# Gate columns of the in-projection in a load of their own, and products of zeros ahead of the first work of TensorE

## The diff under test

`front_w` loses the 256 gate columns. They come in a tensor of their own, `gate_in_w`, from SyncE's queue behind its half of `front_w`. `latent_w` moves from there to a place behind the loads of experts 0 and 1, and `low_w` and `w_o_t` move with it. TensorE multiplies ten times zeros of 512 columns as soon as VectorE's first memset is done, and once zeros of 256 columns behind the two turned tiles. It waits for the gate columns just ahead of their products.

```diff
-        w_in_s = field(front_s, 2 * DI)
+        w_in_s = field(front_s, DI)
...
             sp.dma_start(X[0:P // 2, :, :], x[0:P // 2]).then_inc(s_x, 16)
             sp.dma_start(front_s[0:P // 2, :], front_w[0:P // 2]).then_inc(s_front, 16)
-            sp.dma_start(latent_s[:, :], latent_w).then_inc(s_aw, 16)
+            sp.dma_start(w_gate_s[:, :], gate_in_w).then_inc(s_gw, 16)
             sp.dma_start(mamba_s[:, :], mamba_w).then_inc(s_mw, 16)
-            for dst, src in ((low_s, low_w), (w_o_s, w_o_t)):
-                sp.dma_start(dst[:, :], src).then_inc(s_aw, 16)
...
             expert(0)
             expert(1)
+            for dst, src in ((latent_s, latent_w), (low_s, low_w), (w_o_s, w_o_t)):
+                sp.dma_start(dst[:, :], src).then_inc(s_aw, 16)
             sp.wait_ge(s_ab, 1)
...
-            def keep_clock(n, bank):
+            def keep_clock(n, bank, cols=512):
 
                 for _ in range(n):
-                    pe.matmul(PS[:, bank, :], still[:, 0:P], still[:, :], start=True, stop=True)
+                    pe.matmul(PS[:, bank, 0:cols], still[:, 0:P], still[:, 0:cols], start=True, stop=True)
 
             def mamba_pe():
+                pe.wait_ge(s_zero, 1)
+                keep_clock(10, 7)
                 pe.wait_ge(s_ident, 1)
                 for c in range(C):
                     pe.wait_ge(s_xn, c + 1)
                     pe.transpose(PS[:, c, 0:P], xn[:, c, :], eye).then_inc(s_xn_ps, 1)
+                keep_clock(1, 7, 256)
                 pe.wait_ge(s_front, 2 * 16)
...
+                pe.wait_ge(s_gw, 16)
                 for c in range(C):
                     first = TAPS - 1 + c * P
-                    mm = pe.matmul(PS[:, 4, c * DI:(c + 1) * DI], xn_t[:, first:first + P], w_in_s[:, DI:2 * DI],
+                    mm = pe.matmul(PS[:, 4, c * DI:(c + 1) * DI], xn_t[:, first:first + P], w_gate_s[:, :],
                                    start=True, stop=True)
                 mm.then_inc(s_z_ps, 1)
```

More of the change, by code:

```diff
@@ L28, with hybrid_kernel @@
 MASKED = -1e30
-def hybrid_kernel(nc, x, front_w, mamba_w, moe_w, latent_w, low_w, w_o_t, out):
+def hybrid_kernel(nc, x, front_w, gate_in_w, mamba_w, moe_w, latent_w, low_w, w_o_t, out):
     C, D = x.shape[1], x.shape[2]
@@ L85, in hybrid_kernel @@
         front_s = sb("front_s", [P, front_w.shape[1]])
+        w_gate_s = sb("w_gate_s", [P, DI])
         mamba_s = sb("mamba_s", [P, mamba_w.shape[1]])
@@ L187, in hybrid_kernel @@
         attn.close()
-        s_x = sem("s_x"); s_front = sem("s_front"); s_mw = sem("s_mw"); s_aw = sem("s_aw"); s_out = sem("s_out")
+        s_x = sem("s_x"); s_front = sem("s_front"); s_gw = sem("s_gw"); s_mw = sem("s_mw"); s_aw = sem("s_aw"); s_out = sem("s_out")
         s_raw = [sem(f"s_raw{k}") for k in range(1 + NE)]
@@ L1512 @@
     shared = dict(
-        front_w=np.concatenate([a["in_proj_w"].T, on_partitions(a["conv_w"].reshape(-1, a["conv_w"].shape[-1])),
+        front_w=np.concatenate([a["in_proj_w"].T[:, :a["in_proj_w"].shape[0] // 2], on_partitions(a["conv_w"].reshape(-1, a["conv_w"].shape[-1])),
                                 on_partitions(a["conv_b"].reshape(-1, 1)),
                                 on_partitions(np.repeat(a["D"], a["in_proj_w"].shape[0] // 2 // len(a["D"])).reshape(-1, 1))], axis=1),
+        gate_in_w=a["in_proj_w"].T[:, a["in_proj_w"].shape[0] // 2:],
         mamba_w=np.concatenate([on_partitions(a["dt_w"].T), on_partitions(a["B_w"].T), on_partitions(a["C_w"].T),
@@ L1529 @@
     args = [nc.dram_tensor(k, in_maps[0][k].shape, F32, kind="ExternalInput").ap()
-            for k in ("x", "front_w", "mamba_w", "moe_w", "latent_w", "low_w", "w_o_t")]
+            for k in ("x", "front_w", "gate_in_w", "mamba_w", "moe_w", "latent_w", "low_w", "w_o_t")]
     o = nc.dram_tensor("out", in_maps[0]["x"].shape, F32, kind="ExternalOutput").ap()
```

## The program it belongs to

```python
x = x + mamba(_layernorm(x), ...)      # in_proj 128 -> 512, conv of 4 taps, scan over 256 rows
x = x + ffn(_layernorm(x), ...)        # shared expert + top 2 of 8
x = x + attention(_layernorm(x), ...)  # 16 heads of 8, latent projections
x = x + ffn(_layernorm(x), ...)

def mamba(hidden, ...):
    x, z = split(hidden @ in_proj_w.T, 2)        # z: the gate columns, 256 of 512
    x = silu(conv1d(x, conv_w) + conv_b)         # per channel, causal
    dt = softplus(x @ dt_w.T + dt_b)
    ...                                          # scan with x, dt, B, C
    y = layernorm(y) * silu(z)
    return y @ out_proj_w.T
```

## The kernel as it stood

| what | value |
|---|---|
| time, median of 3 | 117.56 us |
| span of the profiled execution, slowest core (core 0) | 116.5 us |
| its spans on the eight cores, 0 to 7 | 116.5, 113.3, 116.2, 114.3, 115.5, 116.0, 114.3, 115.5 us |
| mean granted TensorE clock, every core | 1.000 |
| busy share of core 0: TensorE, VectorE, ScalarE, GpSimd | 90%, 68%, 69%, 40% |
| `front_s<-front_w`, from issue to landing, core 0 | 131 KB in 3.4 us (SyncE's queue), 131 KB in 5.6 us (ScalarE's) |
| `mamba_s<-mamba_w`, from issue to landing, core 0 | 662 KB in 6.9 us |

### Its profile

The page is one execution under the profiler, slowest core; times in us unless marked ns, Lnnn a source line. Parts: engine busy times, 40 slices in busy tenths (PEclk is TensorE's granted clock), DMA queues, the critical chain, the costliest instruction groups (busy, mean ns, idle before and its releaser), DMA issues.

```text
span 116.5 us, 2334 instructions; the slowest of 8 cores (113.3 to 116.5 us)
## 1 busy us (share of the span) xinstructions
PE 105.2 (90%) x817; PEld 88.4 (76%) x817; DVE 79.5 (68%) x225; ACT 79.8 (69%) x178; POOL 46.3 (40%) x70
## 2 busy tenths in 40 slices
PE   0259989999999999999999879999989999999992
PEld 0147868977799999999854546667549999999991
DVE  2528069977568645999765689872583895897781
ACT  2540577666889999999435895777178897777720
POOL 6259307999401889999300176444000000000000
PEclk9999999999999999999999999999999999999999
DMA  2998006668273082000000000000000005400001
GB/s 49 135 246 307 1 0 196 196 220 238 82 214 128 15 267 87 0 8 0 0 0 0 0 3 0 6 0 0 6 0 0 0 3 176 193 0 0 0 0 45
DMA packets 2939, 8.20 MB, mean 70 GB/s; under 512 B 592, under 2 KB 1008, under 8 KB 2928
## 3 DMA queue, kind: packets, MB, share of 16 engines
q1 hardware_dynamic: 2624, 7.80, 21.9%
q10 hardware_dynamic: 304, 0.27, 1.2%
HBM read 7.91 MB, written 0.15 MB: 69 GB/s over the span
## 4 chain that ended last, share of the span: by engine, by line
PE 77%; DVE 7%; ACT 5%; DMA 5%; issue 2%; DVEq 1%; ACTq 1%; POOL 0%
PE PS L862 8%; PE PS L896 8%; PE PS L867 7%; PE PS L897 7%; PE PS L898 7%; PE PS L863 7%; DMA front_s<-front_w 5%; PE PS L712 3%; PE PS L965 3%; PE PS L1069 3%; PE PS L1050 2%; PE PS L1040 2%; PE PS L1015 1%; PE PS L732 1%; PE PS L694 1%
## 5 line engine op out<-in xcount | busy, mean ns | idle before, releaser
L1305 DVE TENSOR_TENSOR h_lo<-PS,h_hi 128x512 fp32r<-128x512 f32 x34 | 23.2, 686 | 10.2 <-ACT PS L563 9.8
L345 POOL TENSOR_TENSOR w_lo<-raw,w_hi 128x512 fp32r<-128x512 f32 x18 | 22.9, 1291 | 13.5 <-ACT w_hi L490 13.5
L562 ACT ACTIVATE h_hi<-PS 128x512 fp32r<-128x512 f32 (+1 forms) x38 | 22.6, 595 | 4.6 <-PE PS L867 4.6
L563 ACT ACTIVATE PS<-PS 128x512 f32<-128x512 f32 x34 | 21.1, 619 | 0.0
L862 PE MATMUL PS<-XH,w_hi 128*128 128x256 f32 x72 | 20.4, 284 | 0.5 <-DVE XH L1297 0.4
L896 PE MATMUL PS<-h_hi,w_hi 128*128 128x256 f32 x72 | 20.4, 283 | 0.0
L867 PE MATMUL PS<-XL,w_hi 128*128 128x256 f32 x72 | 20.3, 282 | 0.0
L897 PE MATMUL PS<-h_hi,w_lo 128*128 128x256 f32 x72 | 20.1, 280 | 0.0
L898 PE MATMUL PS<-h_lo,w_hi 128*128 128x256 f32 x72 | 20.1, 279 | 0.0
L863 PE MATMUL PS<-XH,w_lo 128*128 128x256 f32 x72 | 20.0, 279 | 0.0
L862 PEld LDWEIGHTS PS<-XH,w_hi 128*128 128x128 f32 x72 | 13.5, 188 | 0.8 <-DVE XH L1297 0.8
(11 more groups left out here) (232 smaller groups left out, 200.8 us busy)
## 6 DMA issues: line engine op xcount, KB each, us to landing
raw<-moe_w SPq DMA_DIRECT2D x9, 512.0 KB, 4.5
gates_b<-gates_d SPq DMA_DIRECT2D x2, 768.0 KB, 5.2
mamba_s<-mamba_w SPq DMA_DIRECT2D x1, 662.0 KB, 6.9
gates_b<-gates_d SPq DMA_DIRECT2D x2, 256.0 KB, 3.6
front_s<-front_w SPq DMA_DIRECT2D x1, 131.0 KB, 3.4
front_s<-front_w ACTq DMA_DIRECT2D x1, 131.0 KB, 5.6
X<-x SPq DMA_DIRECT2D x1, 64.0 KB, 2.3
X<-x ACTq DMA_DIRECT2D x1, 64.0 KB, 2.8
```

Of the source, the lines that this page charges most:

```text
L345: pool.tensor_tensor(w_lo[:, k, part, :], raw[:, k, part, :], w_hi[:, k, part, :].bitcast(F32), ALU.subtract).then_inc(s_w_lo, 1)
L562: act.activation(h_hi[:, n % RING, cols], PS[:, n % RING, cols], ACT.Silu)
L563: act.activation(whole(n, cols), PS[:, n % RING, cols], ACT.Silu).then_inc(m_hi[m], 1)
L1305: dve.tensor_tensor(h_lo[:, n % RING, cols], whole(n, cols), h_hi[:, n % RING, cols].bitcast(F32), ALU.subtract).then_inc(m_lo[m], 1)
```

## Forecast, written ahead of the run

The prediction took the first 14 us as bound by front weights and half-speed TensorE. An earlier gate's Silu gains 3.6 us, late large weights cost some 0.6, so about 3.1 off 117.56 gives 114.4 us, between 113.5 and 115.7.

## On the chip

The edit cost 7.9% of the run time.

The change makes the kernel slower: 126.79 us (median of 4 runs, 126.75 to 127.59) against 117.54 us (median of 4, 117.37 to 118.06), a ratio of 1.079 with a 95% interval of 1.071 to 1.087. The forecast was 114.4 us.

The account below looks back on a forecast made before the run.

Parts of the forecast that it names:

- The front weights land at 5 to 6 us: Front load: each half falls from 131 to about 66 KB, landing at 5 to 6 us, against 7.03 on core 0.
- The zeros bring TensorE to full speed near 5 us: TensorE before the taps: zeros run from about 1.2 us, clock up near 5 us; core 0's turned rows perhaps 0.3 us later.
- The gate's Silu starts at 10.1 us instead of 13.69: Gate's Silu on core 0, behind taps and convolution: starts at 10.1 us instead of 13.69, a gain of 3.6 us.
- Two terms of the sum: Core 0: tap passes 7.3 to 9.1 us; VectorE's half of the convolution ends at 9.6, gate's Silu starts at 10.1.
- A core that gets the large weights late gains 0.6 us less: Large weights behind the gate's Silu cap the gain: on core 6 they reach GpSimd's copy at 10.48 us; some 0.6 us less.
- The slowest core gains 3.1 us, and nothing later takes it back: Whole kernel, slowest core: 117.56 less 3.1 gives 114.4 us, kept to the end as core 1's lead of 3.17 us was.
- the return to the lower clock while TensorE waits for weights: Rival at the front-weight wait: zeros only delay turned rows, 117.9 us; no own chance, within 0.5% 0.06, slower 0.04.

## Afterwards

### Why the prediction was wrong: the clock that the forecast took for granted

**The main cause.** The changed kernel is slower in the measured comparison because TensorE's granted clock fell to 0.81 between 11 and 12 us and stayed there to the end, on all eight cores of the profiled execution; before the change it was 1.000 on all of them. At that clock a core takes 124.3 to 125.0 us. In one of the four executions of the changed kernel in this same comparison two neighbouring cores kept 1.000. They took 113.3 and 112.9 us, and the other six 124.6 to 125.1 us. In later sessions, too, the cores of the changed kernel that kept 1.000 took 112.8 to 114.2 us. So the clock costs some 11 us, and what the change gains cannot pay for it. In the profile the cost is spread over everything that TensorE does. The median duration of the first product of the experts' up-projection is 303 ns instead of 278, its weight load takes 220 ns instead of 188, and in the 10 us from 100 us on the slowest core starts 78 products where before it started 88. The one transfer in its chain of waits, that of the large weights, has ended at 9.9 us, before the clock falls.

**Where the time went, on the slowest core of each profile.** VectorE begins the first gated rows at 24.54 us before (core 0) and at 22.59 us after (core 1), a lead of 1.95 us. In the sessions without the early drop the changed kernel reached that point at 20.5 to 21.7 us on every core. On core 0 it takes 11.33 us from its first B or C product to that point with the drop (10.70 to 22.03 us) and 10.04 us without it (10.70 to 20.74 us), so the drop had by then eaten 1.3 us of the lead. From there to the end it is 91.9 us before and 102.4 us after, 10.5 us more. Together the span grows by 8.5 us, and the time by 9.25.

**Step by step.**

- *The front weights land at 5 to 6 us.* They did: the half on ScalarE's queue was issued at 1.42 us and took 4.2 us, so it landed at 5.6 us on the slowest core, against 7.03 us before. It took 3.5 to 4.3 us on the eight cores.
- *The zeros bring TensorE to full speed near 5 us.* They did, in time for the tap passes but not on every core near 5 us. The ten products of zeros took 3.6 to 3.9 us on four cores; on the other four they took 4.45 us, with 0.43 us from one to the next throughout, so full speed came there only after 5.5 us. The eight tap passes then took 1.97 us on every core, against 2.36 to 3.75 us before. With the loads changed and the zeros left out, they took up to 3.75 us again.
- *The gate's Silu starts at 10.1 us instead of 13.69.* It started at 9.88 us on that core, and at 10.34 us at the latest on any. Two terms of the sum were off and partly cancelled: the tap passes began at 7.01 us, not 7.3, and from the end of VectorE's half of the convolution to the gate's Silu it took 0.67 us (before the change 0.95 us on core 1), where the forecast left 0.5.
- *A core that gets the large weights late gains 0.6 us less.* One did: its B and C products began at 11.28 us, 0.58 us after those of core 0, whose tap passes had begun within 0.02 us of its own. (3.6 less 0.6 is 3.0 us; the forecast wrote 3.1.)
- *The slowest core gains 3.1 us, and nothing later takes it back, as the lead of the fastest core before was kept.* This step failed. That lead was read from cores that all had a clock of 1.000, and the forecast took for granted that the changed kernel would be given the same. It listed the return to the lower clock while TensorE waits for weights as the way to a loss, with 117.9 us, and never a drop under load. As a sum for cores whose clock does not fall it was sound. Up to the gated rows the slowest core gained 2.9 us or more where the clock held (21.66 us at the latest against 24.54), and the cores of the changed kernel that kept 1.000 to the end have spans of 112.8 to 114.2 us against 116.5 us of the slowest core before. In three later sessions, in which both kernels lost some time to a later drop, the change took 118.00 against 120.24 us, 117.11 against 120.02 and 119.80 against 121.39, so 1.6 to 2.9 us less; the 1.6 us are not clear of the scatter.

**Which part gains what.** Where the clock does not fall early, the zeros alone took 119.02 against 121.07 us in one session, 118.50 against 120.24 in the next and 117.39 against 120.02 in a third; the loads alone 120.47 against 121.07 and 119.35 against 120.24. The zeros are worth 1.7 to 2.6 us, the loads 0.6 to 0.9, of which the 0.6 is not clear of the scatter. At the start of the gated rows, before any clock had fallen, the slowest core of each profile stood at 22.0 to 22.1 us with the zeros alone, at 22.9 to 23.0 us with the loads alone and at 21.4 to 21.7 us with both, against 24.54 us before in the comparison.

**What is shown and what is not.** That the clock made the loss is shown: the duration of a product and the count of products per stretch agree, and in one and the same execution the two cores that kept 1.000 were more than 11 us shorter than the other six. What made it fall is not. It falls between 11.0 and 12.0 us, about when the first loads end, on seven cores within the B and C products and on core 1 in the eight products just ahead of them, 0.3 us before its B and C products begin. On core 1 they still moved 301 GB/s in the microsecond before, on core 7 only 11 GB/s from 11.0 to 11.5 us, and there it fell at 12.0 us. The change also draws the cores together: these products begin at 10.58 to 11.28 us on all eight cores, against 11.35 to 14.41 us before. This would fit a limit on what the cores draw at once, which no run here measures. But in three other sessions the same kernel ran the same schedule to within a few tenths of a microsecond (these products began at 10.50 to 11.63 us), and the clock held for nearly 30 us longer. In the comparison itself two cores were once spared. So the schedule alone does not bring the early drop, and what else it takes, the chip or something that changes from one execution to the next, is open. In none of the four later sessions did it come, and in none did the kernel before keep 1.000 on all eight cores, as it had in the comparison. So no run tells whether the zeros, the cores being close together, or the loads behind them set it off. Putting the expert loads off was meant to tell the last apart. It could not, as the clock never fell early in its session; the kernel took 122.84 against 121.07 us, 1.8 us more than the kernel before.

The page "TensorE: Matmul & The Clock Gate" of the Trainium skill describes, in the section "Seeing it yourself", a peak-current limiter that takes a whole die to 13/16 of its clock once three of its cores run dense matmuls, and holds it while the load lasts. The profiled execution of the comparison agrees in level (0.81) and in its hold to the end on all eight cores. In another of its executions cores 2 and 3 kept 1.000 beside 0 and 1 of the same die at 0.829 and 0.830, so there it was not the whole die. The later sessions agree in level only: there pairs of cores fell while the other pair of the same four kept 1.0, and the clock came back within some 5 to 15 us, in the middle of the same dense products.

### What to carry to other kernels

This kernel keeps TensorE 90% busy on eight cores, and its clock can fall to 0.81 although no wait in the profile shows it. So a change that packs such work tighter needs a rival in its forecast in which the granted clock falls to 0.81: price it by the stretch that is bound by TensorE (here some 11 us on 113). When a result contradicts a forecast, read the clock of every core first, set cores that kept their clock beside cores that did not, and repeat the comparison in other sessions before the change is judged: this one is 7.9% slower in one comparison, and in three others its median is 1.3 to 2.4% lower. Bringing TensorE to full speed with idle products before the first real ones is worth its time by itself: the tap passes went from up to 3.75 us to 1.97 us.

### What the runs showed of the hardware

- There is a third level between 1.2 and 2.4 GHz. The granted clock fell to 0.81 of 2.4 GHz in the midst of dense products. It fell to 0.50 behind a wait: with the expert loads issued late, TensorE of core 0 did nothing for 2.82 us, and the clock was 0.50 from 20 to 23 us.
- Sessions differ in it. In the comparison the kernel before kept 1.000 to its end and the changed one had 0.81 from 11 us on. In four later sessions, on four chips, the changed kernel and its parts kept 1.0 up to some 38 to 44 us and then fell for some 5 to 15 us at a time, once or twice (cores 4 and 5 of one execution never), and the kernel before had means of 0.95 to 1.0. The same kernel before took 117.54 us in the comparison and 120.02 to 121.39 us there.
- It falls by pairs of neighbouring cores. Their mean clocks agree within 0.001 in the execution shown of the zeros alone (0.990 and 0.990, 0.980 and 0.979, 0.975 and 0.975, 0.951 and 0.952). In one of the changed kernel, cores 4 and 5 kept 1.000 where 6 and 7 had 0.975, and in one of the comparison cores 2 and 3 kept 1.000 where 0 and 1 had 0.829 and 0.830. The fall behind a wait is a core's own: with the late expert loads core 0 had a mean of 0.972 beside 0.987 of core 1.
- The granted clock in the windows reads 1.00 from the start, also while products run at half speed. In the timeline the weight loads of the first zeros stand 0.43 us apart, which for 512 columns is 1.2 columns in a nanosecond, and the granted clock of that stretch is 1.00 all the same; the spacing tells the level there, not the column:

```profile
1.66 0.15 PEld L695 LDWEIGHTS PS<-still 128*128 128x128 bf16 x1 [0.28 <-issue]
...
2.09 0.15 PEld L695 LDWEIGHTS PS<-still 128*128 128x128 bf16 x1 [0.28 <-issue]
...
2.52 0.15 PEld L695 LDWEIGHTS PS<-still 128*128 128x128 bf16 x1 [0.28 <-issue]
```

The window over them, with the granted clock in its third column from the end:

```profile
0.00:5.00 5.00, 3.67 (x10) 1.23 (x10) 1.99 (x9) 1.99 (x5) 2.67 (x15) 1.00 0.58 87
```
